# Three of sixteen products with B on GpSimd, and four buffers for states and C

## The diff under test

States 3, 12 and 15 of each batch get their product `dt * B` from GpSimd. TensorE copies their row of B into another bank, which the output matmuls also use, ScalarE moves it to SBUF, and GpSimd multiplies, two states ahead in its queue. The buffers of states and of C become four each. The waits are counted anew.

```diff
@@ -1381,8 +1381,9 @@
         pick = carve("pick", [P, 2 * STATE, P], BF16)
         neg_a = carve("neg_a", [P, 2, STATE])
         db = carve("db", [P, 4, SEQ])
-        sta = carve("sta", [P, 2, SEQ])
-        cs = carve("cs", [P, 2, SEQ])
+        sta = carve("sta", [P, 4, SEQ])
+        cs = carve("cs", [P, 4, SEQ])
+        bs = carve("bs", [P, SEQ])
         yc = carve("yc", [P, 4, SEQ])
         yf = carve("yf", [P, 2, SEQ])
         lnx = carve("lnx", [P, TPB, H])
@@ -1532,6 +1533,24 @@
         da = bank[:, DA_B:DA_B + 2, :]
 
         Y_LAG = 3
+        ON_POOL = (3, 12, 15)
+        N_POOL, N_DVE = len(ON_POOL), STATE - len(ON_POOL)
+
+        def made_by(s):
+
+            return sum(k <= s for k in range(STATE) if k not in ON_POOL)
+
+        def pooled(b, s):
+
+            return b * N_POOL + ON_POOL.index(s) + 1
+
+        def last_of_bank(b, s):
+
+            for k in range(s - 1, -1, -1):
+                if k % 2 == s % 2 and k not in ON_POOL:
+                    return b * N_DVE + made_by(k)
+            last = max(k for k in range(STATE) if k % 2 == s % 2 and k not in ON_POOL)
+            return (b - 1) * N_DVE + made_by(last)
 
         def batches_on(eng, batch):
             batch(0, False)
@@ -1541,12 +1560,15 @@
         def scan_vector(v):
             v.wait_ge(sg("dt_ready"), 5)
 
-            def scan(u, s):
-                p = s % 2
+            def scan(b, s):
+                u = b * STATE + s
                 v.wait_ge(sg("da_ready"), u + 1)
-                v.wait_ge(sg("db_ready"), u + 1)
-                need(v, "yc_ready", u - 1)
-                nc.vector.tensor_tensor_scan(sta[:, p], da[:, p], db[:, s % 4], 0.0, ALU.mult, ALU.add).then_inc(sg("state_ready"), 1)
+                if s in ON_POOL:
+                    v.wait_ge(sg("dbp_ready"), pooled(b, s))
+                else:
+                    v.wait_ge(sg("db_ready"), b * N_DVE + made_by(s))
+                need(v, "yc_ready", u - 3)
+                nc.vector.tensor_tensor_scan(sta[:, s % 4], da[:, s % 2], db[:, s % 4], 0.0, ALU.mult, ALU.add).then_inc(sg("state_ready"), 1)
 
             def final(b):
                 v.wait_ge(sg("y_summed"), 16 * b + 16)
@@ -1570,14 +1592,17 @@
                         final(b - 1)
                     if back and s == 8:
                         result(b - 1)
-                    v.wait_ge(sg("b_done"), u + 1)
-                    need(v, "state_ready", u - 3)
-                    nc.vector.tensor_tensor(db[:, s % 4], at_b(dt, b), bank[:, BB + s % 2, :], ALU.mult).then_inc(sg("db_ready"), 1)
-                    if s > 0 or back:
-                        scan(u - 1, (s - 1) % STATE)
+                    if s not in ON_POOL:
+                        v.wait_ge(sg("b_done"), b * N_DVE + made_by(s))
+                        need(v, "state_ready", u - 3)
+                        nc.vector.tensor_tensor(db[:, s % 4], at_b(dt, b), bank[:, BB + s % 2, :], ALU.mult).then_inc(sg("db_ready"), 1)
+                    if s > 0:
+                        scan(b, s - 1)
+                    elif back:
+                        scan(b - 1, STATE - 1)
 
             batches_on(v, batch)
-            scan(BATCH * STATE - 1, STATE - 1)
+            scan(BATCH - 1, STATE - 1)
             final(BATCH - 1)
             result(BATCH - 1)
             v.wait_ge(sg("f_stats"), BATCH)
@@ -1594,8 +1619,12 @@
                     act.sem_inc(sg("act_go"), 1)
                     nc.scalar.activation(da[:, s % 2], at_b(dt, b), ACT.Exp, scale=neg_a[:, 1, s:s + 1]).then_inc(sg("da_ready"), 1)
                     act.wait_ge(sg("c_done"), u + 1)
-                    need(act, "yc_ready", u - 1)
-                    nc.scalar.activation(cs[:, s % 2], bank[:, CB + s % 2, :], ACT.Identity).then_inc(sg("cs_ready"), 1)
+                    need(act, "yc_ready", u - 3)
+                    nc.scalar.activation(cs[:, s % 4], bank[:, CB + s % 2, :], ACT.Identity).then_inc(sg("cs_ready"), 1)
+                    if s + 2 in ON_POOL:
+                        act.wait_ge(sg("bp_done"), pooled(b, s + 2))
+                        need(act, "dbp_ready", pooled(b, s + 2) - 1)
+                        nc.scalar.activation(bs[:, :], bank[:, O_B, :], ACT.Identity).then_inc(sg("bs_ready"), 1)
                     if back and s == 4:
                         residual_rows(b - 1)
 
@@ -1616,10 +1645,16 @@
                     u = b * STATE + s
                     if back and s == Y_LAG - 1:
                         gate(b - 1)
+                    if s + 2 in ON_POOL:
+                        pool.wait_ge(sg("bs_ready"), pooled(b, s + 2))
+                        need(pool, "state_ready", u - 1)
+                        pool.sem_inc(sg("pool_go"), 1)
+                        nc.gpsimd.tensor_tensor(db[:, (s + 2) % 4], at_b(dt, b), bs[:, :],
+                                                ALU.mult).then_inc(sg("dbp_ready"), 1)
                     pool.wait_ge(sg("state_ready"), u + 1)
                     pool.wait_ge(sg("cs_ready"), u + 1)
                     need(pool, "y_summed", u - 3)
-                    nc.gpsimd.tensor_tensor(yc[:, s % 4], sta[:, s % 2], cs[:, s % 2], ALU.mult).then_inc(sg("yc_ready"), 1)
+                    nc.gpsimd.tensor_tensor(yc[:, s % 4], sta[:, s % 4], cs[:, s % 4], ALU.mult).then_inc(sg("yc_ready"), 1)
 
             def gate(b):
                 pool.wait_ge(sg("y_read"), b + 1)
@@ -1642,7 +1677,10 @@
 
             def output(b):
                 pe.wait_ge(sg("yf_ready"), b + 1)
-                need(pe, "res_ready", b)
+                if not isinstance(b, int) or b < BATCH - 1:
+                    pe.wait_ge(sg("bs_ready"), pooled(b + 1, 3))
+                else:
+                    pe.wait_ge(sg("bs_ready"), pooled(b, 15))
                 for k in range(TPB):
                     i = nc.tensor.matmul(bank[:, O_B, k * H:(k + 1) * H], yf[:, 1, k * P:(k + 1) * P], par("w_out"),
                                          start=True, stop=True)
@@ -1651,9 +1689,10 @@
             def batch(b, back):
                 for s in range(STATE):
                     u = b * STATE + s
-                    need(pe, "db_ready", u - 1)
-                    nc.tensor.matmul(bank[:, BB + s % 2, :], pick[0:ROWS, s, :], at_b(bc3, b)[0:ROWS],
-                                     start=True, stop=True).then_inc(sg("b_done"), 1)
+                    if s not in ON_POOL:
+                        need(pe, "db_ready", last_of_bank(b, s))
+                        nc.tensor.matmul(bank[:, BB + s % 2, :], pick[0:ROWS, s, :], at_b(bc3, b)[0:ROWS],
+                                         start=True, stop=True).then_inc(sg("b_done"), 1)
                     need(pe, "cs_ready", u - 1)
                     nc.tensor.matmul(bank[:, CB + s % 2, :], pick[0:ROWS, STATE + s, :], at_b(bc3, b)[0:ROWS],
                                      start=True, stop=True).then_inc(sg("c_done"), 1)
@@ -1663,6 +1702,13 @@
                         summed(b - 1, STATE - Y_LAG + s)
                     if back and s == 4:
                         output(b - 1)
+                    ahead = {0: 3, 10: 12, 13: 15}.get(s)
+                    if ahead is not None:
+                        need(pe, "bs_ready", pooled(b, ahead) - 1)
+                        if back and ahead == 12:
+                            pe.wait_ge(sg("res_ready"), b)
+                        nc.tensor.matmul(bank[:, O_B, :], pick[0:ROWS, ahead, :], at_b(bc3, b)[0:ROWS],
+                                         start=True, stop=True).then_inc(sg("bp_done"), 1)
 
             batches_on(pe, batch)
             for s in range(STATE - Y_LAG, STATE):
```

## The program it belongs to

```python
dt = jax.nn.softplus(dt)
dA = jnp.exp(jnp.einsum('bld,ds->blds', dt, A))
dB = jnp.einsum('bld,bls->blds', dt, Bm)
def step(state, inputs):
    dA_t, dB_t, C_t = inputs
    state = state * dA_t + dB_t
    y_t = jnp.einsum('bds,bs->bd', state, C_t)
    return (state, y_t)
...
y = y + D_param * xc
y = y * jax.nn.silu(z)
out = jnp.einsum('bld,ed->ble', y, W_out)
```

## Baseline

| | |
|---|---|
| median of three runs | 1228.0 us (1227.89 to 1228.3) |
| the profiled execution, its own time | 1224.99 us |
| its span in the profile | 1223.1 us |
| mean granted TensorE clock | 0.805 |
| VectorE (DVE), busy | 743.8 us (61%) |
| TensorE matmul (PE), busy | 807.9 us (66%) |
| GpSimd (POOL), busy | 564.8 us (46%) |
| ScalarE (ACT), busy | 556.6 us (46%) |
| 128 scans of the stage, first and last start | 671.3 and 913.9 us |

### Profiler output for the unedited kernel

One profiled execution on the slowest core, in us unless ns is written; L12 is line 12 of the kernel. 1 busy time (PEld: TensorE's weight loads), 2 busy tenths in 40 slices (PEclk: granted clock), 3 DMA queues, 4 the chain that ended last, 5 costly groups with the idle time before them and its releaser, 6 DMA issues.

```text
span 1223.1 us, 16078 instructions
## 1 busy us (share of the span) xinstructions
PE 807.9 (66%) x3624; PEld 437.7 (36%) x3625; DVE 743.8 (61%) x2094; ACT 556.6 (46%) x1283; POOL 564.8 (46%) x616
## 2 busy tenths in 40 slices
PE   0379558881685999962663888888882224999910
PEld 0123135541553566641220233333322222666610
DVE  2134778867563233356774999999987861333364
ACT  0020512134621455543666666666665422555572
POOL 1010033415337713617740767666666377507254
PEclk9999855565599899995777999999995556999965
DMA  9900000000001423431100000000000012325222
GB/s 302 279 0 1 0 1 1 0 1 0 0 20 57 123 86 88 132 129 57 27 7 0 0 1 0 0 0 0 0 0 1 5 43 86 117 70 129 85 78 77
DMA packets 80126, 61.26 MB, mean 50 GB/s; under 512 B 5712, under 2 KB 75344, under 8 KB 79440
## 3 DMA queue, kind: packets, MB, share of 16 engines
q1 hardware_dynamic: 51056, 29.93, 8.2%
q0 software_dynamic: 8192, 16.79, 4.9%
q10 hardware_dynamic: 20832, 14.03, 3.6%
HBM read 29.27 MB, written 31.46 MB: 50 GB/s over the span
## 4 chain that ended last, share of the span: by engine, by line
PE 37%; POOL 20%; DVE 16%; issue 15%; ACT 6%; ACTq 3%; DMA 2%; DVEq 0%; POOLq 0%; SPq 0%
PE bank L1224 12%; PE bank L1242 6%; POOL big L1096 5%; POOL sorted_rows L1083 5%; DVE scratch L1549 4%; PE bank L342 4%; POOL rstd L182 3%; POOL scratch L1622 3%; PE bank L1234 3%; ACTq L375 3%; DVE scratch L1575 2%; PE bank L1219 2%; ACT big L869 1%; DVE st L156 1%; PE bank L1640 1%
## 5 line engine op out<-in xcount | busy, mean ns | idle before, releaser
L1622 POOL TENSOR_TENSOR scratch<-scratch 128x512 f32<-128x512 f32 x128 | 162.6, 1270 | 111.2 <-DVE scratch L1549 107.8
L1096 POOL DMA_INDIRECT big<-made_rows,row_of x128 | 125.6, 981 | 181.2 <-DMA made_rows<-scratch 140.4
L1278 DVE TENSOR_TENSOR scratch<-scratch,bank 128x256 f32<-128x256 f32 x160 | 67.3, 421 | 207.5 <-ACT scratch L1260 207.5
L1640 PE MATMUL bank<-scratch,pk 128*128 128x512 f32 x256 | 149.8, 668 | 34.7 <-POOL scratch L1622 24.0
L1224 PE MATMUL bank<-experts_up,scratch 128*128 x320 | 168.9, 610 | 0.0
L1083 POOL DMA_INDIRECT sorted_rows<-big,row_of x128 | 123.6, 966 | 80.8 <-issue 37.8
L1549 DVE TENSOR_TENSOR_SCAN scratch<-bank,scratch 128x512 f32<-128x512 f32 x128 | 155.3, 1214 | 0.5
L182 POOL TENSOR_TENSOR rstd<-var,pow_c 128x4 f32<-128x4 f32 (+1 forms) x73 | 83.9, 1149 | 140.8 <-DVE var L167 107.8
L1260 ACT ACTIVATE scratch<-bank 128x256 f32<-128x256 f32 x160 | 61.3, 383 | 97.8 <-PE bank L1224 97.8
L1598 ACT ACTIVATE scratch<-bank 128x512 f32<-128x512 f32 x128 | 76.1, 595 | 63.4 <-POOL scratch L1622 62.9
L1242 PE MATMUL bank<-experts_down,scratch 128*128 x640 | 98.8, 277 | 0.2
(11 more groups left out here) (259 smaller groups left out, 1509.4 us busy)
## 6 DMA issues: line engine op xcount, KB each, us to landing
sorted_rows<-zeros ACTq DMA_DIRECT2D x4, 2560.0 KB, 20.5
scratch<-sorted_rows SPq DMA_DIRECT2D x40, 256.0 KB
made_rows<-scratch SPq DMA_DIRECT2D x40, 256.0 KB, 2.2
experts_up<-up ACTq DMA_DIRECT2D x1, 2304.0 KB, 9.0
xres<-x SPq DMA_DIRECT2D x4, 512.0 KB, 9.0
sorted_rows<-big,row_of POOLq DMA_INDIRECT x128, 2.2
big<-made_rows,row_of POOLq DMA_INDIRECT x128, 2.5
experts_up<-up SPq DMA_DIRECT2D x1, 2048.0 KB, 8.7
```

Of the source, the lines that this page charges most:

```text
L1096: nc.gpsimd.indirect_dma_start(dst[k][:, t, :], None, made_d[n][h][:, :], bass.IndirectOffsetOnAxis(ap=row_of[:, k, t:t + 1], axis=0)).the ...
L1622: nc.gpsimd.tensor_tensor(yc[:, s % 4], sta[:, s % 2], cs[:, s % 2], ALU.mult).then_inc(sg("yc_ready"), 1)
L1640: nc.tensor.matmul(bank[:, Y_B, :], ident, yc[:, s % 4], start=(s == 0), stop=(s == STATE - 1)).then_inc(sg("y_summed"), 1)
```

## Measured

The kernel needs nearly the same time, 0.34% more.

The changed kernel takes 1232.3 us (median of 14 runs, 1226.99 to 1234.42) against 1228.1 us before (14 runs): a ratio of 1.0034, 95% interval 1.0019 to 1.005. It is slower by 4.2 us, a third of a per cent. Single executions of one kernel fall into groups a few microseconds apart (before 1223 to 1225 and 1228 to 1229.5 us, after 1227 to 1228, 1230.5 to 1231 and 1232 to 1234.5 us), so that a median moves by some microseconds with the share of each group, and the ratio with its interval, which is not the quotient of the medians, is the safer figure. The profiled execution took 1230.51 us, its span is 1228.7 us, its mean granted clock 0.806.

What follows compares the result with a forecast made beforehand. VectorE was taken to set the pace in the second block's scan. Per full batch 2.6 us lost against 1.7 won gave +0.9, +6 over seven, taken as +4: predicted 1232 us, range 1219 to 1241.

Steps and rivals of the forecast that it cites:

- What is removed: Second block's scan: 3 of 16 products with B leave VectorE, 24 x 0.58 = 13.9 us gone, all on the path.
- The delay: Loop from scan(s) to VectorE's product for s+4: slack 0.6 us; GpSimd's next product with C comes 0.7 us late.
- The stalls: VectorE in a full batch: 0.9 us at state 12, 0.4 at state 15, 1.3 at state 3; 2.6 us lost.
- The sum per full batch: Scan of second block: 2.6 us lost against 1.7 us won, +0.9 us per full batch, +6 us over seven.
- the walk: Queues followed through one batch's moved states, giving +0.9 us; held to overstate rather than understate.
- The forecast of +4 us: Whole kernel: +6 us over seven batches, taken as +4 us since the first may gain and the walk overstates.
- may gain a little: First batch of the scan: it has no gate, so it may gain a little; no size given.
- The additional copy of B: TensorE's queue: the extra copy ahead of the usual one adds about 0.2 us to the loop.
- The four buffers: Buffers of states and C: they remove waits of ScalarE that VectorE did not feel.
- The way to the other side: Queues recover between the three states, about 0.2 us lost per state: 1228 - 13.9 + 5 = 1219 us; faster 0.27.

## Review

### Why the prediction was right, and where it was not

The main cause: a loop over engines that each work in order, short of slack. From the scan of a state, GpSimd's product of the states with C, TensorE's sum and TensorE's next copy of B must all be through before VectorE can make its product with B four states on. A product with B put ahead of the product with C in GpSimd's queue delays this loop by more than VectorE gains. Shown by two runs: with GpSimd's product with B left out and all else of the change kept, the kernel took 1222.0 instead of 1232.3 us; with TensorE's sum one state later, so that the loop has one more state of time, the same three moved products won 11.7 us (1211.3 against 1223.1 us; an estimate from the batches puts 7 us of it to the products and the rest to TensorE's clock) instead of costing 4.2 us.

- What is removed: forecast 3 products of 0.58 us per batch, 1.74 us, 13.9 us in all. With slack given this held: VectorE's busy time in a batch at full clock fell from 29.75 to 27.96 us, by 1.79 us, though its waits grew by 1.0 us and only 0.8 us of a batch was won. In the changed kernel the busy time fell from 29.75 to 28.36 us, by 1.4 us. An estimate for most of the missing 0.3 us: records of VectorE in a row overlap by 0.08 us (a scan of 1.22 us from 709.62, the next product from 710.76), and a wait ends such an overlap: that batch has four waits, one with no product moved has one.
- The delay: forecast that the loop has 0.6 us of slack and that GpSimd's product with C comes 0.7 us late behind a product with B. Measured at state 1, two states ahead of the moved state 3: it starts 0.89 us behind its scan instead of 0.17 us, 0.7 us late. GpSimd takes 1.27 us for a product that VectorE makes in 0.66 us, a ratio of 1.92. The Trainium skill, "GPSIMD Engine Reference", section 3.1, has 1.96 for a longer one, an addition of 2048 elements, and this trace is close to it.
- The stalls: forecast 0.9 us for state 12, 0.4 us for state 15 and 1.3 us for state 3 in a full batch, 2.6 us. Measured over the seven full batches: 0.8 us at states 11 to 14, 0.6 us at state 1, 1.6 us at states 4 and 5, together 3.0 us per batch, and 2.5 us in the one at full clock. State 3 is the dear one, as forecast, because the gate and the output matmuls queue behind its delay: with state 3 given back to VectorE the kernel took 1224.3 us against 1226.3 us of the kernel before beside it, no measurable difference, and a batch at full clock 30.15 instead of 31.04 us.
- The sum per full batch: forecast +0.9 us from a hand walk through one batch. At full clock it is +0.97 us (31.04 us, one batch, against 30.07 us with no product moved), so the walk came out right, though it weighed 2.6 us of stalls against 1.7 us won and the trace has 2.4 us more idle time against 1.4 us less busy time. As granted, the clock was kinder to the changed kernel: the skip terms of the first and last batch lie 214.9 us apart before and 220.0 us after, 5.1 us or +0.7 us per batch, where seven times 0.97 is 6.8 us.
- The clock: the walk had no term for it. TensorE fell to half clock in all seven full batches of the kernel before and in six of the changed kernel. With the four buffers alone such a batch took 30.74 us, one without 30.07 us; in the changed kernel it was 31.58, once 32.04, against 31.04 us.
- The forecast of +4 us was the +6 us of seven batches cut by judgement, because a walk was held to overstate. The measured +4.2 us came mainly from +0.97 us per batch and a clock that took back about 1.7 us over the seven. That the two numbers agree so closely is luck; the sign and the size of the queue's cost are not.
- The first batch "may gain a little": this step failed. From the first scan to the first skip term it took 31.5 us before and 31.9 us after. It stalled 2.6 us against 1.0 us, although it has no gate. The largest stall, 1.1 us at state 4, stayed with GpSimd's product left out (1.2 us), so it is not GpSimd's; the granted clock was 0.50 there.
- The additional copy of B, forecast at 0.2 us each: in the one batch that can be compared, at a mean clock of 0.95 in both kernels, leaving three out gave 0.1 us together. But without 21 of them the whole kernel took 1239.3 us, at a lower clock.
- The four buffers, forecast to remove waits that VectorE did not feel: alone they gave a ratio of 0.999 (0.997 to 1.001).
- The way to the other side was that the queues recover between the three states, for 1219 us. They recover around states 12 and 15 well enough to come out even, and not around state 3.

What stays open: why the clock falls in some batches and holds in others that look the same. It decides a few microseconds in each of these kernels.

### What to carry to other kernels

Before work goes from the busiest engine to an idle one, follow the loop that comes back to the busiest engine, add the moved work to the delay of its slowest link, and compare that with the slack per turn, not with the idle share of the engine that takes it. GpSimd was 46% busy over the whole span, but 21.5 of 30.9 us in a batch of this stage, and with the short loop even its free time was no place for the work. If the loop is short, first lengthen it (here one more state between product and sum, two changed numbers), then move the work; and keep moved work away from the point of the batch where several one-time steps share the same queues. When two kernels are compared, compare batches with the same granted clock as well: a change that seems to win time by slack may win it by the clock, as the later sum alone did here for the most part (30.07 us per batch at full clock with it and without it, yet 5.3 us in the whole time).

### What the runs showed of the hardware

- A kernel with less work on TensorE was slower. With 21 matmuls of 0.38 us taken out of the stage, its granted clock in the halves of the stage was 0.88 and 0.89 instead of 0.91 and 0.96, and the time rose from 1232.3 to 1239.3 us. The values of that row of B were zero in this run, so it is not separated whether the missing matmuls or the values changed the clock. In the batch shown the clock fell to the lower of its two levels (1.2 instead of 2.4 GHz) after a wait of 1.77 us, on an engine that was busy 80% of the stage. The changed kernel had the same wait at the same point of the batch and kept the full clock there. A sum took 2.08 us at the lower level and 1.12 us at the higher. That there are just these two levels is also what the Trainium skill says ("TensorE: Matmul & The Clock Gate", Part 1), and the 0.50 and 1.00 of the 2 us stretches agree.
- The clock fell in batches where TensorE never waited 2 us at a time. In every full batch of the kernel before TensorE waited 1.87 us for GpSimd's product (in one until 717.43), and from 720 to 722 us the granted clock was 0.50, the sum of 719.14 taking 1.87 us. In the batch of the changed kernel from 797.76 to 828.80 us it waited 1.76 and 1.88 us and the clock stayed at 1.00. With the changed kernel and the sum one state later its waits were 1.5 us at most and the clock stayed at 1.00 in all seven batches; in the kernel before with that sum the waits were 1.6 us at most and it fell in two of seven. The length of the wait alone does not tell.
- A 128x512 product on GpSimd beside VectorE's work did not slow either: the scan's mean stayed at 1214 ns with 24 more of them, and GpSimd's product with C at 1270 ns. VectorE's product with B went from 665 to 674 ns, but it has 675 ns also with GpSimd's product left out.
